# Second routing of a macaron layer moved to eight neighbouring tokens per partition

## The diff under test

Partition p of a batch now holds tokens 8p to 8p+7 in the second routing. Loads and stores of the residual and of `xn_rows` and `out` take 8 KB per partition. The output product reads its stationary operand, which lies with tokens along the free axis, eight columns apart, and so leaves the tokens in this layout. The places are made as in the first routing: VectorE copies the one-hot choices and scans them over a partition's eight tokens first, and the two counting matmuls then have 16 columns instead of 128. The steps on VectorE are put at other places of its order.

```diff
-        acc1_t, xn_t, out_t = tok(acc1), tok(xn_d), tok(out)
+        acc1_t = tok(acc1)
-        x_w, acc1_w, xn_w = wide(x_in), wide(acc1), wide(xn_d)
+        x_w, acc1_w, xn_w, out_w = wide(x_in), wide(acc1), wide(xn_d), wide(out)
+        spaced = lambda a: a.rearrange("p (q t) -> p t q", t=NT)
...
-                sp.dma_start(xr[:], acc1_t[b, :, :, :]).then_inc(R[1].x, 16)
+                sp.dma_start(xr[:], acc1_w[b, :, :, :]).then_inc(R[1].x, 16)
...
-                sp.dma_start(xn_t[b, :, :, :], xn_r[:]).then_inc(R[1].xnst, 16)
+                sp.dma_start(xn_w[b, :, :, :], xn_r[:]).then_inc(R[1].xnst, 16)
-                sp.dma_start(out_t[b, :, :, :], xr[:]).then_inc(R[1].stored, 16)
+                sp.dma_start(out_w[b, :, :, :], xr[:]).then_inc(R[1].stored, 16)
...
-                    s = slice((2 * j + t) * P, (2 * j + t + 1) * P)
-                    last = split_product(o[:, t * C:(t + 1) * C], lambda k: ygh[:, k, s], lambda k: ygl[:, k, s], *w_parts(W_P, C))
+                    i = 2 * j + t
+                    last = split_product(o[:, t * C:(t + 1) * C], lambda k: spaced(ygh[:, k, :])[:, i, :], lambda k: spaced(ygl[:, k, :])[:, i, :], *w_parts(W_P, C))
...
-                pe.wait_ge(R[1].link, b * LINKS + OH_LINK)
+                pe.wait_ge(R[1].link, b * LINKS + SCAN_LINK)
...
-                flat = oh[:].rearrange("p k t e -> p (k t e)")
-                pe.matmul(o[:, 0:RT * E], before, flat, start=True, stop=True)
-                pe.matmul(o[:, RT * E:2 * RT * E], ones[:], flat, start=True, stop=True).then_inc(full, 1)
+                whole = scn[:, :, :, NT - 1:NT].rearrange("p k e x -> p k (e x)")
+                pe.matmul(o[:, 0:TOPK * E], before, whole, start=True, stop=True)
+                pe.matmul(o[:, TOPK * E:2 * TOPK * E], ones[:], whole, start=True, stop=True).then_inc(full, 1)
...
+                    did(dve.tensor_copy(by_t(cnt[:]), oh[:]))
+                    did(dve.tensor_tensor_scan(flat(scn[:]), K_["restart"], flat(cnt[:]), 0.0, ALU.mult, ALU.add))
...
-                    did(dve.tensor_copy(by_t(cnt[:]), whole))
-                    dve.tensor_tensor(pos[:], ahead, by_t(cnt[:]), ALU.subtract).then_inc(A.v_r, 1)
+                    did(dve.tensor_tensor(rank0[:], half(bank[1][:, 0:TOPK * E]), base[:], ALU.add))
+                    dve.tensor_tensor(base[:], half(bank[1][:, TOPK * E:2 * TOPK * E]), base[:], ALU.add).then_inc(A.v_r, 1)
...
-                    did(dve.tensor_tensor(pos[:], pos[:], by_t(scn[:]), ALU.add))
-                    did(dve.tensor_tensor(pos[:], pos[:], base[:].unsqueeze(2).to_broadcast([P, TOPK, NT, E]), ALU.add))
+                    did(dve.tensor_tensor(pos[:], by_t(scn[:]), rank0[:].unsqueeze(2).to_broadcast([P, TOPK, NT, E]), ALU.add))
...
+                    did(dve.tensor_scalar(sel[:, 3, :], sel[:, 3, :], -1.0, None, ALU.add))
...
                 choice_part(b - 2, 1)
+                places(b - 2, 0)
                 gating(b - 1, 0)
...
-                places(b - 2, 0)
+                places(b - 2, 1)
```

More of the change, by code:

```diff
@@ L34 @@
 CONST_COLS = dict(ident=P, before=P, causal=HB, headmean=P, pairmask=32, pairsel=2,
-                  revexp=E, restart=RT * E, slotbase=RT, mhalf=RT, ids=2 * NT)
+                  revexp=E, restart=RT * E, slotbase=RT, mhalf=RT, ids=NT)
 def const_at():
@@ L1366, in places @@
                     did, after, n = steps(S, b, OH_LINK)
-                    dve.wait_ge(A.v, nth[1]["counts", b, 0])
-                    ahead = bank[1][:, 0:RT * E].rearrange("p (k t e) -> p k t e", k=TOPK, t=NT)
-                    whole = bank[1][:, RT * E:2 * RT * E].rearrange("p (k t e) -> p k t e", k=TOPK, t=NT)
-                    did(dve.tensor_copy(by_t(cnt[:]), whole))
-                    after(OH_LINK + 1)
-                    dve.tensor_tensor(pos[:], ahead, by_t(cnt[:]), ALU.subtract).then_inc(A.v_r, 1)
-                if part == 1:
-                    did, after, n = steps(S, b, OH_LINK + 1)
+                    after(OH_LINK)
+                    did(dve.tensor_copy(by_t(cnt[:]), oh[:]))
+                    after(OH_LINK + 1)
+                    did(dve.tensor_tensor_scan(flat(scn[:]), K_["restart"], flat(cnt[:]), 0.0, ALU.mult, ALU.add))
+                    assert n[0] == SCAN_LINK
+                if part == 1:
+                    did, after, n = steps(S, b, SCAN_LINK)
+                    half = lambda a: a.rearrange("p (k e) -> p k e", k=TOPK)
+                    dve.wait_ge(A.v, nth[1]["counts", b, 0])
+                    did(dve.tensor_tensor(rank0[:], half(bank[1][:, 0:TOPK * E]), base[:], ALU.add))
+                    after(SCAN_LINK + 1)
+                    dve.tensor_tensor(base[:], half(bank[1][:, TOPK * E:2 * TOPK * E]), base[:], ALU.add).then_inc(A.v_r, 1)
+                if part == 2:
+                    did, after, n = steps(S, b, SCAN_LINK + 1)
                     dve.wait_ge(S.exp, b + 1)
@@ L1377, in places @@
                     did(dve.tensor_tensor(key[:], oh[:], ex[:].unsqueeze(1).to_broadcast([P, TOPK, NT, E]), ALU.mult))
[L1378 to L1381, removed]
+                    did(dve.tensor_tensor(pos[:], by_t(scn[:]), rank0[:].unsqueeze(2).to_broadcast([P, TOPK, NT, E]), ALU.add))
+                if part == 3:
+                    did, after, n = steps(S, b, SCAN_LINK + 4)
+                    after(SCAN_LINK + 2)
@@ L1382, in places @@
                     did(dve.reciprocal(red[:, 3, :], red[:, 2, :]))
-                    after(OH_LINK + 3)
+                    after(SCAN_LINK + 3)
                     did(dve.tensor_reduce(sel[:, 1, :], key[:].rearrange("p k t e -> p (k t) e"), AX.X, ALU.add))
-                    after(OH_LINK + 4)
-                    dve.wait_ge(A.v_r, nth[1]["counts", b, 0])
-                    did(dve.tensor_tensor(pos[:], pos[:], by_t(scn[:]), ALU.add))
-                    after(OH_LINK + 7)
-                    did(dve.tensor_tensor(pos[:], pos[:], base[:].unsqueeze(2).to_broadcast([P, TOPK, NT, E]), ALU.add))
@@ L1390, in places @@
[L1390 to L1398, removed]
+                    after(SCAN_LINK + 4)
@@ new lines, in places @@
+                    did(dve.tensor_tensor(pos[:], pos[:], oh[:], ALU.mult))
+                if part == 4:
+                    did, after, n = steps(S, b, SCAN_LINK + 7)
+                    after(SCAN_LINK + 6)
+                    did(dve.tensor_tensor(kt(sel[:, 2, :]), kt(sel[:, 1, :]), red[:, 3, :].unsqueeze(1).to_broadcast([P, TOPK, NT]), ALU.mult))
+                    after(SCAN_LINK + 7)
+                    did(dve.tensor_reduce(sel[:, 3, :], pos[:].rearrange("p k t e -> p (k t) e"), AX.X, ALU.add))
+                    after(SCAN_LINK + 9)
+                    dve.wait_ge(A.v_r, nth[1]["counts", b, 0])
+                    did(dve.tensor_scalar(sel[:, 3, :], sel[:, 3, :], -1.0, None, ALU.add))
@@ L1484, in start_route @@
                 dve.memset(base[:], 0.0).then_inc(S0.base, 1)
-                dve.tensor_copy(ids[:], K_["ids"][:, r * NT:(r + 1) * NT]).then_inc(S0.base, 1)
+                dve.tensor_copy(ids[:], K_["ids"]).then_inc(S0.base, 1)
                 dve.wait_ge(S0.base, (2, 6)[r])
@@ L1808, in sequence @@
                 mask(n + 4, 0)
-                places(b - 2, 1)
+                places(b - 2, 2)
                 carry(n + 4, 0)
@@ L1815, in sequence @@
                 carry(n + 4, 1)
-                places(b - 2, 2)
                 places(b - 2, 3)
+                places(b - 2, 4)
                 carry(n + 5, 0)
@@ L1900, in shape_constants @@
     put("mhalf", -0.5)
-    put("ids", np.concatenate([p[:, None] * NT + np.arange(NT)[None, :], np.arange(NT)[None, :] * P + p[:, None]], 1))
+    put("ids", p[:, None] * NT + np.arange(NT)[None, :])
     half = np.arange(0, D, 2, dtype=np.float32)
```

## What the kernel has to compute

```python
x = x + 0.5 * ffn(layernorm(x))     # 8 experts, top 2, capacity 1024 per expert and choice
x = x + attn(layernorm(x))          # 16 heads, decay mask, group norm, gate, @ w_proj.T
x = x + 0.5 * ffn(layernorm(x))
# in ffn: an expert takes its tokens in token order, and those past the capacity are dropped:
indices = jnp.argsort(top_expert); pos = offsets[:, None] + slot[None, :]
valid = slot[None, :] < tpe[:, None]
```

## The kernel as it stood

| what | value |
|---|---|
| device time, median of 3 runs | 2535.68 us (2534.76 to 2536.55) |
| the profiled execution, its span | 2531.42 us, 2529.6 us |
| busy over the span: TensorE, VectorE, ScalarE, GpSimd | 2215.2, 1354.1, 988.7, 1144.1 us |
| 1080 to 1160 us (middle stage, no routing yet) | TensorE busy 77.78 us, granted clock 1.00 |
| 1400 to 1480 us (middle stage, a full period) | TensorE busy 63.28 us, VectorE 51.89 us, granted clock 0.85 |
| 1640 to 1760 us (the last two batches drain) | TensorE busy 18.00, 19.20 and 1.92 us in each 40 us, clock 0.54, 0.54, 0.50 |
| 2000 to 2200 us (second expert products) | TensorE busy 200.00 us, granted clock 1.00 |

### One profiled run, no edit

One profiled execution on the slowest core, in us unless ns is written; L12 is line 12 of the kernel. 1 busy time (PEld: TensorE's weight loads), 2 busy tenths in 40 slices (PEclk: granted clock), 3 DMA queues, 4 the chain that ended last, 5 costly groups with the idle time before them and its releaser, 6 DMA issues.

```text
span 2529.6 us, 57520 instructions
## 1 busy us (share of the span) xinstructions
PE 2215.2 (88%) x22468; PEld 1936.0 (77%) x22468; DVE 1354.1 (54%) x3371; ACT 988.7 (39%) x2141; POOL 1144.1 (45%) x911
## 2 busy tenths in 40 slices
PE   3559999999999995997878878842999999999998
PEld 3548998999999994776656657731899999999997
DVE  5655554555555543675746756632555555555553
ACT  3334443444444432453434434422434444443442
POOL 2564887444444432223433434435444444444443
PEclk9999999999999997998978979955999999999999
DMA  7422555444344323112333231224343344344332
GB/s 307 132 76 67 83 89 83 97 96 94 80 93 98 77 47 114 36 55 33 53 35 53 52 35 36 53 84 77 56 103 80 91 96 93 79 93 96 78 94 32
DMA packets 150725, 203.91 MB, mean 81 GB/s; under 512 B 28656, under 2 KB 129904, under 8 KB 147440
## 3 DMA queue, kind: packets, MB, share of 16 engines
q1 hardware_dynamic: 93200, 133.93, 19.5%
q0 software_dynamic: 57344, 67.42, 17.4%
HBM read 132.34 MB, written 69.21 MB: 80 GB/s over the span
## 4 chain that ended last, share of the span: by engine, by line
PE 73%; issue 9%; POOL 6%; DVE 4%; DMA 4%; SPq 1%; ACT 1%; another core or an unknown queue 1%; POOLq 0%; DVEq 0%; ACTq 0%
PE bank L568 25%; PE bank L579 25%; PE bank L651 9%; PE bank L739 3%; POOL slot_table L332 3%; PE bank L557 2%; PE bank L772 2%; POOL acc L376 1%; PE bank L707 1%; DMA slot_table<-pay,idx 1%; PE bank L757 1%; PE bank L722 1%; PE bank L811 1%; POOL xe L361 1%
## 5 line engine op out<-in xcount | busy, mean ns | idle before, releaser
L1009 ACT ACTIVATE h<-bank 128x512 f32<-128x512 f32 x512 | 306.0, 598 | 859.0 <-PE bank L568 858.3
L1550 DVE CAST hh<-h 128x512 fp32r<-128x512 f32 x512 | 222.4, 434 | 698.6 <-ACT h L1009 698.4
L579 PE MATMUL bank<-w2h,hh 128*128 128x256 f32 x2048 | 582.7, 285 | 0.0
L579 PE MATMUL bank<-w2h,hl 128*128 128x256 f32 x2048 | 580.1, 283 | 0.0
L579 PE MATMUL bank<-w2l,hh 128*128 128x256 f32 x2048 | 579.9, 283 | 0.0
L361 POOL DMA_INDIRECT xe<-xn_rows,tab x256 | 273.8, 1070 | 316.3 <-issue 265.6
L568 PE MATMUL bank<-xh,w1h 128*128 128x512 f32 x1024 | 406.1, 397 | 2.9 <-ACT h L1009 2.9
L579 PEld LDWEIGHTS bank<-w2h,hh 128*128 128x128 f32 x2048 | 391.6, 191 | 19.1
L579 PEld LDWEIGHTS bank<-w2l,hh 128*128 128x128 f32 x2048 | 391.9, 191 | 17.2
L568 PE MATMUL bank<-xl,w1h 128*128 128x512 f32 x1024 | 405.0, 396 | 0.0
L568 PE MATMUL bank<-xh,w1l 128*128 128x512 f32 x1024 | 399.3, 390 | 0.0
(11 more groups left out here) (212 smaller groups left out, 3367.3 us busy)
## 6 DMA issues: line engine op xcount, KB each, us to landing
stg<-in_L_ffn_w SPq DMA_DIRECT2D x64, 1024.0 KB, 5.5
xa<-in_L_attn_x SPq DMA_DIRECT2D x8, 1024.0 KB, 13.7
xn_rows<-xa SPq DMA_DIRECT2D x8, 1024.0 KB, 5.8
xb<-acc SPq DMA_DIRECT2D x8, 1024.0 KB
xr<-acc SPq DMA_DIRECT2D x8, 1024.0 KB, 5.6
xn_rows<-xn_r SPq DMA_DIRECT2D x8, 1024.0 KB
out_rows<-xr SPq DMA_DIRECT2D x8, 1024.0 KB, 4.8
acc<-xr SPq DMA_DIRECT2D x4, 1024.0 KB, 10.5
```

Of the source, the lines that this page charges most:

```text
L579: last = pe.matmul(o, a[:, fj, s], c[:, fj, :], start=(fj == 0 and n == 0 and t % 2 == 0), stop=(fj == FJ - 1 and n == 2), skip_group_chec ...
L1009: act.activation(h32[fj % 2][:], bank[fj % 2][:], ACT.Gelu_apprx_tanh).then_inc(f.gelu, 1)
L1550: dve.tensor_copy(hh[:, fj, :], h32[fj % 2][:]).then_inc(f.hh, 1)
```

## Measured

The edit saved 3.5% of the run time.

The changed kernel takes 2449.97 us (median of 9 runs) against 2536.51 us for the kernel before (median of 10); the ratio is 0.9645, 95% interval 0.9629 to 0.9660. One of the nine runs fell in a slow state, at 7517.90 us, and the ratio leaves it out; without it the median is 2447.91 us. That is about 87 us less, where 7 us had been forecast. The profiled execution took 2456.03 us, with a span of 2454.2 us.

What follows compares the result with a forecast made beforehand. Middle stage: TensorE busiest but not full, its order shared with VectorE; last 120 us: latency. 10 us off against 2 us and 1 us added gave 7 us net, 2528.0 us; range 2505 to 2555 us.

Steps and rivals of the forecast that it cites:

- 7 us of gains in the drain: Last 120 us before the second expert products: 3 us off the payload copy's wait, 4 us off the first gather's.
- 3 us on VectorE and TensorE's counts: Each batch: 1036 ns add and two PSUM reads go, counts shrink; about 1 us per batch, 3 us in all.
- 3 us of costs: Middle stage: some 2 us more for counts waiting on a copy and scan, 1 us for strided weight loads.
- The cost of small pieces: Stores and residual load go from 1 KB to 8 KB pieces; last stores should take perhaps two thirds of their time.
- lie behind these stores: Drain: payload's copy waits 3.4 us for scatters queued behind the stores; 3 us of it was taken off.
- mostly off the path: VectorE's and TensorE's savings of about 1 us in each batch mostly don't shorten the time; 3 us counted.
- forecast as hidden: Output product's 384 matmuls: 213 ns loads hide under 321 ns matmuls; growth up to 108 ns mostly hidden, 1 us allowed.
- the strongest way to a slower kernel: Output product: strided load doubles to 426 ns, adds 40 us, ending at about 2568 us; chance of slower 0.28.
- the added wait: Middle stage: TensorE's counts also wait for VectorE's copy and scan, beyond 6.2 us in 8 batches; some 2 us more.
- the saving: VectorE: the 1036 ns add goes against a copy, a scan and small adds; part of about 1 us per batch.

## Afterwards

### Why the prediction was wrong

**The main cause, stated outright: the second routing's scatters write 8 bytes per token to a table in HBM, and where the tokens of one scatter go to neighbouring slots, transfers of the DMA engines slow down and TensorE stands still.** The prediction's sum has no term for this: it put where the writes land at nothing, though the change moves them. In the kernel before, 128 consecutive tokens were one scatter, and an expert's 16 or so tokens wrote a run of 128 bytes. The change put every eighth token of 1024 into one scatter, so the slots lie some 64 bytes apart. The kernel before with its slots put 64 bytes apart, and its layout kept, took 2405.94 us instead of 2542.36 us. The changed kernel took 2449.97 us instead of 2536.51 us; with spread slots in both, its layout costs 37 us (2443.31 against 2405.94 us), of which its strided weight loads are 23 to 27.

The prediction added up 7 us of gains in the drain (the last 120 us of the middle stage, where the last batches run out), 3 us on VectorE and TensorE's counts, and 3 us of costs. By its own sum that gives 2528.7 us, not the 2528.0 us that it states; nothing hangs on the difference.

- **The cost of small pieces was misread.** The prediction compared the first stage's 50 engine-us per MB (8 KB contiguous on each partition) with the drain's 71 (1 KB) and put the difference down to the size of the pieces. With the three transfers of the changed kernel back at 1 KB the time stayed at 2448.79 us; with 8 KB pieces alone the kernel before took 2541.42 us, ratio 0.9994. The 71 in the drain were stores that ran beside scatters to neighbouring slots. The drain did get cheaper, 9.45 MB at 22.4% of 135 us or 51 engine-us per MB, but for the other reason: with the pieces back at 1 KB it took the same 22.4%, and with 8 KB pieces beside neighbouring slots 29.2%, or 67. The comparison had three differences in it (pieces, order of slots, and which scatters were in flight) and was read as one.

- **The wait was followed the wrong way round.** The prediction saw the scatters "lie behind these stores". It is the scatters that hold up the stores: 1 MB stores in 8 KB pieces landed after 10.0 us beside scatters to neighbouring slots and after 4.1 us beside spread ones. TensorE can stand still without any store. Before, at the start of the drain, it stood for 8.10 us after GpSimd's scatters, the last of them issued at 1649.46 us. The DMA queues of 1640 to 1662 us (busy tenths, then packets, MB, share), and then the packets of 1652 to 1661 us alone:

```profile
DMA  0000000000000020000000000000000000000000
...
q0 software_dynamic: 260, 0.01, 1.0%
q8 instruction: 1, 0.02, 0.6%
...
DMA packets 0, 0.00 MB, mean 0 GB/s; under 512 B 0, under 2 KB 0, under 8 KB 0
```

and TensorE in order of time, with the idle time before each piece:

```profile
1651.97 0.69 PE L739 MATMUL bank<-qm,qkT 32*64 32x128 f32 x4
1660.76 1.50 PE L739 MATMUL bank<-qm,qkT 32*64 32x128 f32 x12 [8.10 <-issue]
```

  No store was in flight there, yet one group of 16 matmuls was cut in two with nothing named that it waited for. The share of a DMA queue counts the packets' own time, 1.0% here; whether writes were still on their way, it does not show. The Trainium skill, "DMA: Bandwidth & Descriptors", section Specifications, says that transfers under 512 B are done as a read-modify-write. The scattered writes have 8 bytes in every version here, so this by itself does not tell near slots from far ones; no run here shows the mechanism.

- **The steady state was taken for untouched.** The prediction placed 7 of its 10 us of gains in the drain and called the rest "mostly off the path". The kernel before had TensorE busy 58.92 us in the 80 us from 1160 us, against 77.78 us in the stretch from 1080 us, nearly all of it before the first scatter of this stage (issued at 1158.30 us). That step down lies just where the second routing's scatters begin, and the table of the profile before shows it too, as 77.78 us against 63.28 us from 1400 us; after the change it is 76.75 us against 75.47 us. TensorE's waits for "issue" add up to 85.8 us in the middle stage before, 13.4 us after the change, 9.9 us with the spread slots alone and 93.9 us with large pieces alone: in all eight versions the sum of these waits is 7 to 21 us where the slots are spread and over 85 us where they are not, whatever else was changed. With less standing still the granted clock was higher too: in the 80 us from 1160 us it was 0.81 before and 0.94 after, as a mean of times at 2.4 and at 1.2 GHz. That is a second part of the gain: with the slots spread in the old layout TensorE was busy 2163.6 us with the instructions that took it 2215.2 us before, at 0.968 against 0.940 over the execution. In the changed kernel the strided loads use most of this up: its busy time is 2216.0 us, and 2180.4 us with contiguous loads.

- **The weight load was forecast as hidden, and is not.** The prediction held a load of 213 ns against a matmul of 321 ns and found 108 ns of room, 1 us in all. Those are durations of overlapping instructions, not the time between them: the matmuls followed each other every 0.12 us before and every 0.24 us after, with loads of 188 ns and 338 ns (medians). Start, duration and operands, before and then after, both at granted clock 1.00:

```profile
1162.38 0.28 PE L651 MATMUL bank<-wTh,ygh 128*128 128x256 f32 x1
1162.50 0.28 PE L651 MATMUL bank<-wTl,ygh 128*128 128x256 f32 x1
1162.62 0.28 PE L651 MATMUL bank<-wTh,ygl 128*128 128x256 f32 x1
...
1172.24 0.41 PE L652 MATMUL bank<-wTh,ygh 128*128 128x256 f32 x1
1172.49 0.41 PE L652 MATMUL bank<-wTl,ygh 128*128 128x256 f32 x1
1172.73 0.40 PE L652 MATMUL bank<-wTh,ygl 128*128 128x256 f32 x1
```

  With the operand read as neighbouring columns again the changed kernel took 2427.03 us, so the strided load costs 23 to 27 us of the 47.6 us that 384 matmuls x 0.124 us would give. The prediction had 1 us for it in its sum and named 40 us as the strongest way to a slower kernel; this side was real, and it was outweighed. The Trainium skill, "SBUF — State Buffer", section Door 1, says that SBUF has lines of 16 bytes and that an access that crosses to a new line each time pays; eight fp32 columns are 32 bytes, and the load's 150 ns more agree.

- **VectorE: the added wait came about as forecast, the saving did not, and both are beside the point.** The counts' wait for VectorE grew from 6.2 to 7.8 us (2 us were forecast). The add of 1036 ns did not bring its microsecond: it takes 379 ns now, but the operation behind it went from 284 to 932 ns, and VectorE's busy time is 1354.6 us against 1354.1. Why the slow place moved is not shown.

- **The drain came as forecast in size, by luck.** The first gather's wait for the scatters fell from 8.5 to 3.7 us, and the payload's wait of 3.4 us went; 4 and 3 us had been forecast, from 8 KB stores that would end earlier. With those pieces back at 1 KB the waits were 3.6 us and none; with 8 KB pieces alone they were 7.5 and 4.9 us. So they went with the order of the slots.

What stays open: why TensorE stands still in the "issue" waits. Late loads of instructions are a guess that the trace does not bear out: in the 8.10 us shown, no queue has a packet, the instruction queue included. How near writes slow other transfers is not shown either. From 8 to 16 bytes most of the cost went, and from 16 to 64 bytes most of the rest, so a size of the block in HBM can't be read from these runs. Of the 37 us between the changed kernel with spread slots (2443.31 us) and the kernel before with spread slots (2405.94 us), 23 to 27 us are the strided load, as measured in the changed kernel; the rest was not taken apart.

### What to carry to other kernels

Look at where a scatter's small writes land, not only at how many there are: putting 8-byte slots 64 bytes apart made this kernel 5.4% faster with its layout, its stores and its products as they were, and the cost had shown up as "issue" waits on another engine and as slow 1 MB transfers. When a stage's engines drop together at one point in the trace, ask what starts there before pricing the change's own operations. And read the rate of a stream of matmuls from their start times, not from the durations of a load and a matmul that overlap.

### What was not expected of the hardware

- Scatters of 128 x 8 bytes to neighbouring addresses took 1.0% of the DMA engines' time in the 22 us shown. Beside such scatters a 1 MB store in 8 KB pieces landed after 10.0 us, beside spread ones after 4.1 us, and TensorE's waits for "issue" over the stage were 85.8 us against 13.4 us.
- A stationary operand read eight fp32 columns apart loads in 338 ns instead of 188 ns, and in rows at granted clock 1.00 a matmul of 256 columns starts every 0.24 us instead of every 0.12 us.
- Pieces of 1 KB and of 8 KB made little difference for 1 MB transfers, 50 and 44 engine-us per MB with spread slots (15.6% and 13.7% of 7680 engine-us for 24.12 MB) and 4.9 and 4.1 us to landing, and none that shows in the kernel's time.
